# Rebuilding the two expert stages of a decoder kernel: x held on the chip, weights stationary, routing inside the shared expert's loop

### What does this kernel compute?

```python
def _swiglu(x, gw, uw, dw):
    return jax.nn.silu(x @ gw) * (x @ uw) @ dw
x = hidden_states.reshape(-1, h)
shared_out = _swiglu(x, shared_gate_w, shared_up_w, shared_down_w)
logits = x @ gate_w
topk_ids = jnp.argmax(logits, axis=-1)
topk_val = jnp.max(logits, axis=-1)
xs = x * jax.nn.sigmoid(topk_val)[:, None]
tokens_per_expert = jnp.zeros((E,), jnp.int32).at[topk_ids].add(1)
order = jnp.argsort(topk_ids)
g = _grouped_mm(xs[order], routed_gate_w, tokens_per_expert)
u = _grouped_mm(xs[order], routed_up_w, tokens_per_expert)
d = _grouped_mm(jax.nn.silu(g) * u, routed_down_w, tokens_per_expert)
...
x = _layernorm(x + (shared_out + d[argsort(order)]))
```

### What does the change do?

- x is loaded once, in five loads, into the tile that later becomes the accumulator; it is turned once, two tiles at a time, and the turned x (`xT`) is kept whole. The logits and the shared expert both read it.
- In the shared expert, gate and up weights are stationary and four tiles of turned x (512 columns) move, so that the product comes out turned already and the four turnings of h go away. Down is as before, two tiles to a bank.
- The routing chain is cut into pieces that DVE runs between the products of steps 2 to 9 of 28 shared steps; its two count products are placed after steps 2 and 6 on PE.
- The zero fills of the row buffers are issued by SP, right behind the loads of x and of the shared weights. Slots are used by the scatter directly, without a copy of the index.
- Four weight buffers (`DEEP`) instead of two, allocated around both stages; once the owners are named, SP loads the weights of the first four tiles during the shared expert.
- In the expert stage the weights are stationary too, and 128 columns of turned rows move. The order of PE is gate(n+1), turn(n+2), up(n+1), down(n). Rows in and rows out have four buffers as well.

```diff
+            for n in range(GROUPS):
+                sp.dma_start(acc[:, n * T:(n + 1) * T, :], x_g[n]).then_inc(x_in[n], 16)
...
+            sp.dma_start(sw[:, :], shared).then_inc(sw_in, 16)
+            sp.wait_ge(zeros_set, 1)
+            sp.dma_start(rows_in.rearrange(...), mid_bcast(zeros[:, :], SLOTS * D // 1024)).then_inc(zeros_out, 16)
...
+            sp.wait_ge(owner_done, 1)
+            for n in range(DEEP):
+                e = sp.value_load(owner_i[0:1, n:n + 1], min_val=0, max_val=E - 1)
+                sp.dma_start(we[:, n, :], experts[e][:, 0:UP]).then_inc(early_in, 16)
+                sp.dma_start(wd[:, n, :], experts[e][:, UP:]).then_inc(early_in, 16)
+            sp.wait_ge(early_in, 2 * DEEP * 16)
...
+            def gate_up(s):
+                b, f, u = s // KF, s % KF, s % 2
+                pe.wait_ge(*sg_done.at(s, -1))
                 for k in range(KD):
-                    mm = pe.matmul(g[u][:, :], xeT[:, u, k * P:(k + 1) * P], gate_w(w, k), start=(k == 0), stop=(k == KD - 1))
+                    mm = pe.matmul(g[u][:, 0:wide(b)], gate_w(sw, k)[:, f * P:(f + 1) * P], xT[:, k, chunk(b)],
+                                   start=(k == 0), stop=(k == KD - 1))
...
+            turn_x(0)
+            for c in range(COUPLES):
+                if c + 1 < COUPLES:
+                    turn_x(c + 1)
+                logits(c)
             pe.wait_ge(sw_in, 16)
-            pe.wait_ge(slot_done, 1)
...
+            for s in range(STEPS):
+                gate_up(s)
+                if s == 2:
+                    totals()
+                if s == 6:
+                    ranks()
+                if s >= KF and s % KF < 2:
+                    down(2 * (s // KF - 1) + s % KF)
+            down(COUPLES - 1)
...
+            choose()
+            for s in range(STEPS):
+                times_up(s)
+                if s == 2:
+                    sum_tiles(0, CUT)
...
+                if s == 9:
+                    name_owners(side)
+                if s >= KF and s % KF < 2:
+                    add_shared(2 * (s // KF - 1) + s % KF)
```

And in the expert stage:

```diff
-            for k in range(KD):
-                mm = pe.matmul(g[u][:, :], xeT[:, u, k * P:(k + 1) * P], gate_w(we[:, u, :], k), start=(k == 0), stop=(k == KD - 1))
+            for f in range(KF):
+                for k in range(KD):
+                    mm = pe.matmul(g[u][:, f * P:(f + 1) * P], gate_w(we[:, s, :], k)[:, f * P:(f + 1) * P],
+                                   xeT[:, u, k * P:(k + 1) * P], start=(k == 0), stop=(k == KD - 1))
...
-                for k in range(KF):
-                    mm = pe.transpose(trh[:, k * P:(k + 1) * P], h[:, u, k * P:(k + 1) * P], ident[:, :])
-                mm.then_inc(htr_done.sem, 1)
...
+            for n in range(count):
+                if n + 1 < count:
+                    gate(n + 1)
+                if n + 2 < count:
+                    turn_rows(n + 2)
+                if n + 1 < count:
+                    raise_up(n + 1)
+                down(n)
```

### Where does the old version spend its time?

How to read it: one execution, slowest core, us unless ns; L and a number is a source line. 1 busy time by engine, 2 the same in 40 slices (tenths; PEclk the granted TensorE clock), 3 DMA queues, 4 the chain that set the end, 5 groups by cost and what they waited for, 6 DMA issues and landing times. The chain is left out here.

```text
span 3799.9 us, 68257 instructions
## 1 busy us (share of the span) xinstructions
PE 3021.0 (80%) x21678; PEld 1815.0 (48%) x21678; DVE 2351.3 (62%) x10231; ACT 2099.1 (55%) x6518; POOL 1442.6 (38%) x2225
## 2 busy tenths in 40 slices
PE   8999996999999824888867888888888875878782
PEld 4555553666666622444434445444444443444441
DVE  2445553666666685666649999999999963111112
ACT  3323221666666602777738998989989871222110
POOL 0222222555555545555524444454444440110005
PEclk9999997999999966888868898898889875999996
DMA  1000001111111011000010000000000005116773
GB/s 68 19 20 16 16 14 43 41 39 42 40 42 39 22 40 54 22 24 24 23 41 19 18 23 20 23 18 21 23 18 23 20 5 196 36 63 224 232 236 115
DMA packets 112064, 192.06 MB, mean 51 GB/s; under 512 B 11150, under 2 KB 95886, under 8 KB 105550
## 3 DMA queue, kind: packets, MB, share of 16 engines
q1 hardware_dynamic: 102094, 166.32, 13.8%
q10 hardware_dynamic: 7200, 14.68, 1.0%
q0 software_dynamic: 2400, 6.56, 0.5%
HBM read 149.90 MB, written 37.62 MB: 49 GB/s over the span
## 5 line engine op out<-in xcount | busy, mean ns | idle before, releaser
L3063 DVE MAX8 sa_cand<-sa_s 128x8 f32<-128x45 f32 (+3 forms) x3328 | 399.2, 189 | 31.2 <-ACT sa_s L2909 31.2
L699 POOL TENSOR_SCALAR ca_p<-ca_p,ca_rec 100x361 f32<-100x361 f32 x512 | 284.4, 575 | 328.5 <-DVE ca_rec L977 328.5
L879 ACT ACTIVATE ca_p<-ca_sm,ca_nb 100x361 f32<-100x361 f32 x512 | 301.7, 591 | 190.6 <-DVE ca_nb L963 182.6
L2668 POOL TENSOR_SCALAR sa_s<-sa_s,sa_unit,sa_nu 128x361 f32<-128x361 f32 (+1 forms) x416 | 261.6, 647 | 204.0 <-DVE sa_nu L3155 204.0
L2792 PE MATMUL sa_tr<-sa_ident,sa_s 128*128 128x128 f32 (+3 forms) x1248 | 232.1, 306 | 113.2 <-ACT sa_pT L2943 99.2
L963 DVE CUSTOM_DVE_ANT_0 ca_sm<-ca_sc,ca_mb 100x361 f32<-100x361 f32 x512 | 251.7, 524 | 53.5 <-PE ca_sc L786 53.5
L2925 ACT ACTIVATE sa_spare_a<-sa_s,sa_nu 128x361 bf16<-128x361 f32 (+1 forms) x416 | 247.3, 596 | 56.3 <-DVE sa_nu L3157 56.3
L2917 ACT ACTIVATE sa_s<-sa_s,sa_nt 128x361 f32<-128x361 f32 (+1 forms) x416 | 248.1, 608 | 23.6 <-DVE sa_nt L3116 23.3
L2792 PEld LDWEIGHTS sa_tr<-sa_ident,sa_s 128*128 128x128 f32 (+3 forms) x1248 | 165.7, 161 | 183.2 <-ACT sa_pT L2943 128.2
L2658 POOL TENSOR_TENSOR sa_over<-sa_cand,sa_tc 128x280 f32<-128x280 f32 (+3 forms) x128 | 99.5, 778 | 400.8 <-DVE sa_tc L3082 263.3
L2778 PE MATMUL sa_sc<-sa_kT,sa_qm 32*128 32x361 f32 (+3 forms) x768 | 228.2, 523 | 23.0 <-ACT sa_s L2909 22.3
(11 more groups left out here) (319 smaller groups left out, 7377.3 us busy)
## 6 DMA issues: line engine op xcount, KB each, us to landing
ea_we<-m_experts SPq DMA_DIRECT2D x40, 1024.0 KB, 6.7
ea_wd<-m_experts SPq DMA_DIRECT2D x40, 512.0 KB
ca_cTs<-cT SPq DMA_DIRECT2D x32, 361.0 KB
sa_cTs<-cT SPq DMA_DIRECT2D x32, 361.0 KB
rows_in<-me_zeros ACTq DMA_DIRECT2D x1, 7168.0 KB
ea_xe<-rows_in SPq DMA_DIRECT2D x40, 128.0 KB
rows_out<-ea_ye ACTq DMA_DIRECT2D x40, 128.0 KB
ca_ms<-mask SPq DMA_DIRECT2D x32, 141.0 KB
```

The costliest lines, as they stand in the source:

```text
L699: ins = pool.tensor_scalar(p[:, r, j, :], p[:, r, j, :], rec[:, r, j:j + 1], 1.0, ALU.mult, ALU.mult)
L879: act.activation(p[:, r, j, :], sm[:, r % 2, j, :], ACT.Exp, bias=nb[:, r % 2, j:j + 1], scale=-1.0, accum_out=den[:, r, j:j + 1]).then_in ...
L2668: pool.tensor_scalar(s[0:rows, u, i, :], s[0:rows, u, i, :], unit[0:rows, :], nu2[0:rows, i:i + 1], ALU.mult, ALU.add).then_inc(p_done.sem, 1)
L3063: ins = dve.max(cand[0:rows, i, q, :], s[0:rows, u, i, PART[q]:PART[q + 1]])
```

### What were the times without the change?

| | us |
|---|---|
| time, median of 3 runs (3803.86 to 3811.04) | 3807.26 |
| the profiled execution's own time | 3801.61 |
| its span in the profile | 3799.9 |
| first operation of `route_rows` (POOL fills the identity) | 3144.76 |
| first turning of x on PE | 3152.88 |
| first operation of `collect_rows` on the chain that ended last | 3732.55 |

### Did it help?

Change in run time: -4.9%.

The changed kernel takes 3617.19 us, median of 4 runs (3614.99 to 3620.41), against 3805.82 of the kernel before (3803.86 to 3811.04, 4 runs): ratio 0.9505, 95% interval 0.9491 to 0.9518. The span of the profile falls from 3799.9 to 3614.9 us. The forecast of 3654 us had the direction right and the size too small; its range ended at 3618.

What follows compares the result with a forecast made beforehand. PE was taken to set the pace from the first turning of x through the expert tiles. Savings of 7 (logits), 20 (routing), 54 (shared expert), 67 (expert stage) and 5 (head) sum to 153, giving 3654 us, 8 in 10 between 3618 and 3692.

Steps and rivals of the forecast that it cites:

- The expert tile: Expert stage: gate and up 4.2, down 2.0, turning 0.4, less overlap, 6.2 us a tile; stage 254 with ends, saving 67.
- the stage of before, 321 us: Expert stage of the kernel before, from 3410.9 to the first gathering at 3732, put at about 7.8 us a tile.
- Routing: Between logits and shared expert: the 29 us wait of PE goes, 9 left for DVE's choosing of experts, saving 20.
- Logits: Before routing: one load of x issued first, instead of two, should bring the logits forward 7 us.
- Shared expert: 189 us for 25 tiles becomes 135: gate and up 47.0 each, down 2.0 a tile; saving 54.
- The 9 us that I took off 144: Shared expert: products come to 144 us, less overlap of pipelined ends, plus routing stalls, taken as 135.
- Transfers just beneath PE: Expert stage: transfers of 1.83 MB a tile need 5.4 us at 243/0.71 GB/s, just beneath PE's 6.2.
- the 5 us of the first weights: Head of the expert stage: weights already present shorten it by about 5 us.
- PE alone set the pace before: From first turning of x to end of expert tiles PE sets the pace; in the expert stage busy 12.68 of 15 us.
- The way to the other side: Expert stage: records cost their whole 272 ns, tile 11.1 us, stage 444, time near 3844; chance of slower 0.03.

### Why the prediction fell short

The main cause of the measured outcome is the expert stage, which fell from 317.6 to 225.8 us, 92 of the 185 us that the span lost. Two limits had to go together there. PE's own chain, with its waits for ACT's copies and the turnings of h, took 7.5 us a tile, and four buffers alone left it there: the stage took 306 us. The two weight buffers held the tiles at about 8 us: with the new chain and only two buffers it took 322 us even with the rows loaded early, and 372 without. With both changed, a tile takes 5.52 us. In PE's chain the order of work counted most. With four buffers and the rows stationary, the new order alone took the stage from 306.4 to 238.5 us, 68 less; with the weights stationary, turning the rows one product early was worth 30 us. Keeping the weights stationary was worth 13 us with the new order, and 50 with the old one, where it also takes away the turnings of h and the wait behind them.

**The expert tile, forecast at 6.2 us: the step that failed.** The forecast added up PE's products without turnings of h and without waits, with the transfers just beneath PE. That mechanism was right and the size was not. I took 32 narrow records at 0.13 us and down at 2.0 us, both from busy times of short batches, and took off 0.4 for overlap. Such a busy time holds the end of the last record in full, which the next batch covers when PE does not wait: from start to start 16 narrow records take 1.78 us (0.111 each) and the down product 1.73, so that the tile is 0.7 us shorter. With the ends of the stage and the weights already present, that is 23 of the 37 us by which the forecast was too high; routing, below, makes 9, and 5 lie between the medians and the profiled executions from which these stretches are read (before 3807.26 against 3801.61, after 3617.19 against 3616.59). The batches from which the 0.13 came held the better figure. This is one of them, with the batch behind it:

```profile
3038.42 1.03 PE L2733 MATMUL sa_proj<-sa_xT,sa_wq 128*128 128x100 f32 x8
...
3039.29 0.82 PE L2792 MATMUL sa_tr<-sa_ident,sa_s 128*128 128x128 f32 x6
```

Its eight records of 100 columns take 1.03 us, but the next batch begins 0.87 us after them: 0.109 us each. The Trainium skill, "TensorE: Matmul & The Clock Gate", section "LDWEIGHTS (loading the stationary operand)", has the time of a weight load as its columns divided by 1.2, in ns; for 128 columns that gives an estimate of 107 ns. The 0.111 us of a record here, with new weights for each, agrees, and so does the 0.109 at 100 columns, where the rate of the wide records (0.43 us for 512 columns) would give 0.084. No run here tests what sets it. The Trainium skill's "Perfetto Trace Analysis", section "Identifying the Most-Contended Engine", warns that the busy share of matmuls measures distance from the limit badly because they are pipelined; the trace agrees, since PE shows 100% busy both at 5.52 us a tile and at the 5.82 of the kernel with the rows stationary.

The forecast also put the stage of before, 321 us, at 7.8 us a tile. Over forty tiles it is 8.0; the sum did not use it.

**Routing, forecast to save 20 of its 29 us: mis-sized by 9.** I expected PE to wait while DVE chose the experts. It did not wait at all: the first shared product starts at 3182.06, as the last logits end, and the choosing (3182.3 to 3187.5) lies under the first two steps. Put back ahead of the shared expert, routing delayed the first shared product by 21.8 us and cost 17.3 us of the kernel's time; the other 8 of the 29 came off the chain itself, which took 21 us there.

**Logits, forecast 7 us earlier because x is loaded once and first:** measured 6.3, from 42.7 to 36.4 us after the stage began. That was near in part by luck. The first turning came 2.9 us sooner after the stage began (5.2 us instead of 8.1); the other 3.4 us came off the turnings and logits, 31.2 us instead of 34.6, of which 3.1 were idle time of PE.

**Shared expert, forecast to save 54 us:** it saved 54.6. The columns stayed (45.1 us for 96 wide up records against 47.0 for 100), and the turnings and waits went. The waits of before are the last column of these groups:

```profile
L3543 PE MATMUL me_g<-me_sw,me_xeT 128*128 128x512 f32 x100 | 50.8, 631 | 11.8 <-ACT me_xeT L3622 11.8
...
L3558 PE MATMUL me_yo<-me_sw,me_hT 128*128 128x256 f32 x200 | 49.9, 392 | 17.2 <-ACT me_hT L3617 17.2
```

After, the same groups have 0.0 and 0.5 us. This is read from the rows; no run put the turnings of the shared expert back. The 9 us that I took off 144 were one guess for overlap and stalls together. PE was busy 118.00 of 118 us from 3182 to 3300, so there was no stall, and the closeness is in part luck.

**Transfers just beneath PE, forecast at 5.4 us a tile by the mean rate:** they did not set the pace; without the weight loads the stage took 226.2 us, the same. But a mean rate says nothing of how far ahead a load must be asked for, and with two weight buffers the sum fails: the stage took 322 us. It held because the change brought four, to which the forecast gave only the 5 us of the first weights; that was luck. Nor did PE alone set the pace before, as the forecast had it: with PE's loop as before, the buffers alone still took 11 us off the stage. Of consistent gaps the Trainium skill's "Perfetto Trace Analysis", section "Optimization Strategy", says that they can mean too few buffers. Here four buffers alone left the gaps where they were (0.52 and 0.73 us in each tile): their cause was the order of work.

**The way to the other side, that narrow records with new weights for each do not overlap and cost 272 ns apiece,** did not come about: records overlap, at 0.111 us each.

### What carries over to other kernels?

Size a dense loop by start-to-start times of batches that run without a wait, not by busy sums, which carry a tail for each batch. When a loop is made shorter, work out again how long before its use each load is asked for: two buffers and PE's chain lay within 0.5 us of each other, so that mending either alone gained little or lost. Put another product between an operation whose result a second engine must copy and the product that needs the copy; here that was worth more than the choice of the stationary operand (each changed alone in the old loop with four buffers, 68 us against 50; each undone alone in the changed kernel, 30 against 13).

### What did the runs show of the hardware?

- Through turnings and logits (3165 to 3180 us) PE was busy 15.00 of 15 us and the granted clock stayed at 0.50 (1.2 GHz); it rose to 1.00 (2.4 GHz) within the first step of wide shared products, where weight loads go from 0.34 to 0.19 us.
- DMA engines at 91% and 322 GB/s over the expert tiles did not slow PE: 225.8 us with the weight loads, 226.2 without.
- With two buffers, a wait of 2.83 us was followed by records at half speed (3.78 us for 16 instead of 1.95), so a wait cost more than its length.
- Narrow products with new weights at every record cost PE almost nothing over wide ones: 1.78 against 1.72 us for one gate product. From start to start a record took 0.43 us with 512 moving columns, 0.216 with 256 and 0.111 with 128; with 100, in an attention block of the kernel before, it took 0.109.
